# Moving VectorE and GpSimd work between the slots of a pipelined decoder block

## The diff under test

On the schedule: the reciprocals of a self-attention group stand one to a slot (25 to 28 after the group's start) where they stood two to a slot (26 and 27); the fold comes a slot later; the output projections of groups 2 and 3 come a slot earlier. GpSimd's two additions for key tile 1 stand in slots 9 and 12 in place of both in 9. In the cross attention, groups 0 to 2 take the second half of the denominator and what follows it a slot later. LN1's statistics and scalings move from slots 66 to 84 to slots 44 to 60, which hold no maxima. LN3's statistics stand one to a slot, those of the last two tiles later; the projection, its transposition and the FFN start one or two slots later. On the engines: the self attention's division, one product of 128x512, is issued by VectorE after the fourth reciprocal, where GpSimd did it.

```diff
-OUT_AT = 33
-PROJ_AT = 14
-FIRST_FFN = 19
+PROJ_AT = 15
+FIRST_FFN = 20
...
-    return OUT_AT + (k if g < 2 else k // 2)
+    return 33 + k if g < 2 else 32 + k // 2
...
+                put(at + 9, AFTER, ("sums", b, x, g, 1, 0))
+                put(at + 12, AFTER, ("sums", b, x, g, 1, 2))
+                put(at + 17, AFTER, ("sums", b, x, g, 3, 0), ("sums", b, x, g, 3, 2))
+                late = 1 if x == CA and g < G - 1 else 0
                 put(at + 19, AFTER, ("denom", b, x, g, 0))
-                put(at + 22, AFTER, ("denom", b, x, g, 1))
-                put(at + 23, AFTER, ("den_copy", b, x, g))
+                put(at + 22 + late, AFTER, ("denom", b, x, g, 1))
+                put(at + 23 + late, AFTER, ("den_copy", b, x, g))
                 if x == SA:
                     for q in range(T):
-                        put(at + 26 + q // 2, OTHER, ("divide", b, g, q))
-                    put(at + 29, OTHER, ("fold", b, g))
+                        put(at + 25 + q, OTHER, ("divide", b, g, q))
+                    put(at + 30, OTHER, ("fold", b, g))
...
-                    put(at + 25, OTHER, ("back_d", b, g))
-                    put(at + 26, OTHER, ("back_r", b, g), ("back_o", b, g))
-                    put(at + 27, OTHER, ("back_add", b, g))
+                    put(at + 25 + late, OTHER, ("back_d", b, g))
+                    put(at + 26 + late, OTHER, ("back_r", b, g), ("back_o", b, g))
+                    put(at + 27 + late, OTHER, ("back_add", b, g))
...
             for t in range(T):
-                put(mid_slot(b, 2 + 2 * t), OTHER, ("stats", 1, b + 1, t))
-            put(mid_slot(b, 9), OTHER, ("rstd", 1, b + 1, (0, 1, 2, 3)))
+                put(sa_slot(b, 44 + t), OTHER, ("stats", 1, b + 1, t))
+            put(sa_slot(b, 48), OTHER, ("rstd", 1, b + 1, (0, 1, 2, 3)))
             for t in range(T):
-                put(mid_slot(b, 11 + 3 * t), OTHER, ("scale", 1, b + 1, t))
+                put(sa_slot(b, 51 + 3 * t), OTHER, ("scale", 1, b + 1, t))
...
-                put(at + KD + 1, OTHER, ("proj_t", b + 1, t))
-                put(at + KD + 2, UNIT, ("proj_lo", b + 1, t))
+                put(at + KD + 2, OTHER, ("proj_t", b + 1, t))
+                put(at + KD + 4, UNIT, ("proj_lo", b + 1, t))
             for g in range(G):
-                at = max(PROJ_AT + KD * T + 3, UNITS * (g + 1) + 1)
+                at = max(PROJ_AT + KD * T + 4, UNITS * (g + 1) + 1)
...
         at = ca_slot(b, UNITS * 3 + 29)
-        for half in (0, 1):
-            put(at + 2 * half, OTHER, ("stats", 3, b, 2 * half), ("stats", 3, b, 2 * half + 1),
-                ("rstd", 3, b, (2 * half, 2 * half + 1)))
+        for t, later in enumerate((0, 1, 10, 14)):
+            put(at + later, OTHER, ("stats", 3, b, t))
+        put(at + 1, OTHER, ("rstd", 3, b, (0, 1)))
+        put(at + 14, OTHER, ("rstd", 3, b, (2, 3)))
         for t in (0, 1):
-            put(at + 2 + t, OTHER, ("scale", 3, b, t))
-            put(at + 4 + t, OTHER, ("norm", 3, b, t))
-            put(at + 5 + t, OTHER, ("norm_lo", 3, b, t))
+            put(at + 3 + t, OTHER, ("scale", 3, b, t))
+            put(at + 5 + t, OTHER, ("norm", 3, b, t))
+            put(at + 6 + t, OTHER, ("norm_lo", 3, b, t))
...
                     nc.vector.reciprocal(den[:, P * q:P * (q + 1)], den[:, P * q:P * (q + 1)]).then_inc(inverted, 1)
+                    if q == T - 1:
+                        u = use(b, SA, g)
+                        dve.wait_ge(inverted, T * (G * b + g + 1))
+                        dve.wait_ge(attn_out, u + 1)
+                        need(dve, div_used, u)
+                        nc.vector.tensor_tensor(attn_div[:], attn_raw[:, g % 2, :], den[:], ALU.mult).then_inc(div_done, 1)
...
-                elif kind == "values" and step[4] % 2:
-                    _, b, x_, g, kt = step
+                elif kind == "sums":
+                    _, b, x_, g, kt, j = step
                     pool.wait_ge(values_done, T * use(b, x_, g) + kt + 1)
-                    for j in (0, 2):
-                        nc.gpsimd.tensor_tensor(probs[:, kt, j:j + 2], probs[:, kt - 1, j:j + 2],
-                                                probs[:, kt, j:j + 2], ALU.add).then_inc(sums, 1)
-                elif kind == "divide" and step[3] == T - 1:
-                    _, b, g, _ = step
-                    u = use(b, SA, g)
-                    pool.wait_ge(inverted, T * (G * b + g + 1))
-                    pool.wait_ge(attn_out, u + 1)
-                    need(pool, div_used, u)
-                    nc.gpsimd.tensor_tensor(attn_div[:], attn_raw[:, g % 2, :], den[:], ALU.mult).then_inc(div_done, 1)
+                    nc.gpsimd.tensor_tensor(probs[:, kt, j:j + 2], probs[:, kt - 1, j:j + 2],
+                                            probs[:, kt, j:j + 2], ALU.add).then_inc(sums, 1)
```

## What the kernel has to compute

```python
def _layernorm(x, axis=-1, eps=1e-05):
    m = jnp.mean(x, axis=axis, keepdims=True)
    v = jnp.var(x, axis=axis, keepdims=True)
    return (x - m) / jnp.sqrt(v + eps)

# self attention: q = k = v = p
p = jnp.einsum('bsd,ed->bse', x, Wv) + bv
scores = jnp.einsum('bhqd,bhkd->bhqk', q, k) / math.sqrt(dk)
attn = jax.nn.softmax(scores, axis=-1)
out = jnp.einsum('bhqk,bhkd->bhqd', attn, v)
return jnp.einsum('bsd,ed->bse', out, Wo) + bo

# cross attention: memory gives keys and values
logits = jnp.einsum('bhqd,bhkd->bhqk', Q, Kh) + b
logits = logits + MASK_VALUE * (1.0 - valid)[:, None, None, :]
weights = jax.nn.softmax(logits, axis=-1)
out = jnp.einsum('bhqk,bhkd->bhqd', weights, Vh)

# FFN, hidden size 1536
h = jax.nn.silu(gate) * up
return jnp.einsum('bsh,dh->bsd', h, wd)

x = x + _L0_attn_ref(_layernorm(x), ...)
x = x + _L0_xattn_ref(ctx_2048, _layernorm(x), ...)
x = x + _L0_ffn_ref(_layernorm(x), ...)
```

## Where the time went without the edit

| | before |
|---|---|
| time, median of 3 runs | 1973.59 us (1972.45 to 1975.52) |
| the profiled execution: time / span | 1972.14 / 1970.3 us |
| granted TensorE clock, mean | 0.96 |
| TensorE (PE) busy | 1748.3 us, 89% |
| VectorE (DVE) busy | 1237.5 us, 63% |
| ScalarE (ACT) busy | 906.1 us, 46% |
| GpSimd (POOL) busy | 948.8 us, 48% |
| the chain that ended last | PE 58%, DVE 21%, POOL 10%, ACT 4%, issue 4%, DMA 2% |

### Its profile

How to read it: one execution, slowest core, us unless ns; L and a number is a source line. 1 busy time by engine, 2 the same in 40 slices (tenths; PEclk the granted TensorE clock), 3 DMA queues, 4 the chain that set the end, 5 groups by cost and what they waited for, 6 DMA issues and landing times.

```text
span 1970.3 us, 34665 instructions
## 1 busy us (share of the span) xinstructions
PE 1748.3 (89%) x13632; PEld 873.5 (44%) x13632; DVE 1237.5 (63%) x2155; ACT 906.1 (46%) x1807; POOL 948.8 (48%) x730
## 2 busy tenths in 40 slices
PE   3886989899898998999999998989989999899979
PEld 2231335453454435553355533555345542555246
DVE  3656667575667657585674757667575756747433
ACT  1462555335552455524653355524555245542632
POOL 1252366524664256633665246643467326662542
PEclk9686999999999999999999999999999999999989
DMA  4732061102401034110511124110341104211000
GB/s 132 155 119 87 9 135 28 45 27 41 114 24 45 20 53 111 35 32 11 114 55 41 27 38 116 29 45 20 49 106 29 42 17 76 66 35 28 12 1 22
DMA packets 109396, 107.86 MB, mean 55 GB/s; under 512 B 38297, under 2 KB 87833, under 8 KB 108209
## 3 DMA queue, kind: packets, MB, share of 16 engines
q1 hardware_dynamic: 107186, 105.37, 22.3%
q10 hardware_dynamic: 2048, 0.27, 0.1%
HBM read 46.58 MB, written 8.41 MB: 28 GB/s over the span
## 4 chain that ended last, share of the span: by engine, by line
PE 58%; DVE 21%; POOL 10%; ACT 4%; issue 4%; DMA 2%; SPq 1%; DVEq 0%; POOLq 0%; ACTq 0%
PE score_a L627 9%; PE work L738 9%; DVE negmax L952 8%; POOL probs L1046 8%; PE score_b L643 7%; PE work L721 6%; PE attn L655 6%; PE attn L661 5%; PE work L704 5%; PE work L676 5%; PE work L600 5%; DVE den L958 4%; DVE hraw L998 2%; DVE th L994 2%; PE work L588 1%
## 5 line engine op out<-in xcount | busy, mean ns | idle before, releaser
L952 DVE TENSOR_REDUCE negmax<-score_a 128x1 f32<-128x512 f32 x1024 | 682.3, 685 | 381.1 <-PE score_a L627 375.2
L1046 POOL TENSOR_TENSOR probs<-probs 128x1024 f32<-128x1024 f32 x256 | 598.2, 2357 | 548.1 <-PE attn L655 360.5
L803 ACT ACTIVATE probs<-score_b 128x512 f32<-128x512 f32 x1024 | 594.9, 598 | 511.7 <-PE score_b L643 504.3
L627 PE MATMUL score_a<-k_stack,q_stack 99*128 99x512 f16 (+1 forms) x1024 | 409.1, 401 | 97.8 <-DVE negmax L952 77.8
L643 PE MATMUL score_b<-q_stack,k_stack 100*128 100x512 f16 (+1 forms) x1024 | 397.0, 390 | 20.6 <-ACT probs L803 18.2
L627 PEld LDWEIGHTS score_a<-k_stack,q_stack 99*128 99x128 f16 (+1 forms) x1024 | 100.4, 98 | 328.1 <-DVE negmax L952 234.8
L1072 POOL TENSOR_TENSOR hid<-hraw,hid 128x256 f16<-128x256 f32 x192 | 134.6, 701 | 225.9 <-ACT hid L848 225.8
L738 PE MATMUL work<-wd,hid 128*128 128x512 f16 x768 | 188.7, 391 | 22.0 <-DVE hraw L998 22.0
L721 PE MATMUL work<-x3T,wg 128*128 128x256 f16 x1536 | 200.9, 274 | 5.6 <-DVE x3T L928 5.6
L721 PE MATMUL work<-x3T,wu 128*128 128x256 f16 x1536 | 200.3, 273 | 0.0
L721 PEld LDWEIGHTS work<-x3T,wg 128*128 128x128 f16 x1536 | 149.2, 98 | 56.7 <-issue 18.0
(11 more groups left out here) (75 smaller groups left out, 1417.4 us busy)
## 6 DMA issues: line engine op xcount, KB each, us to landing
k_stack<-pqT SPq DMA_DIRECT2D x192, 128.0 KB
q_stack<-pqT SPq DMA_DIRECT2D x96, 128.0 KB
xin<-in_x SPq DMA_DIRECT2D x32, 256.0 KB, 7.7
res<-in_x SPq DMA_DIRECT2D x8, 1024.0 KB, 5.4
v_ctx<-in_ctx SPq DMA_DIRECT2D x8, 1024.0 KB, 6.1
keyT<-in_ctx_kT SPq DMA_DIRECT2D x32, 256.0 KB, 3.4
out<-res SPq DMA_DIRECT2D x32, 256.0 KB, 2.0
q_stack<-actT SPq DMA_DIRECT2D x96, 64.0 KB
```

The lines of the kernel that those rows point to most:

```text
L627: nc.tensor.matmul(score_a[:, n % 2, :], q_stack[0:K_MAX[x_], g, j, P * t:P * (t + 1)], k_stack[0:K_MAX[x_], g, j, :], start=True, stop=Tr ...
L803: nc.scalar.activation(probs[:, kt, j, :], score_b[:, n % 2, :], ACT.Exp, scale=(1.0 / (SP_ * SP_ * DH ** 0.5), 1.0 / CA_SCORE)[x_]).then_ ...
L952: nc.vector.tensor_reduce(negmax[:, g % 2, T * j + t:T * j + t + 1], score_a[:, n % 2, :], AX_X, ALU.max, negate=True).then_inc(max_done, 1)
L1046: nc.gpsimd.tensor_tensor(probs[:, kt, j:j + 2], probs[:, kt - 1, j:j + 2], probs[:, kt, j:j + 2], ALU.add).then_inc(sums, 1)
```

## A guess before measuring

TensorE was taken to bound the kernel, busy 1748.3 of 1970.3 us, much of the rest being waits for engines on crowded slots. 15 + 12 + 8 - 6 - 5 = 24 us less gave 1950 us, range 1930 to 1974 us.

## On the chip

About level: a run takes 0.46% more time than it did.

| | before | after |
|---|---|---|
| time, median of 6 runs each | 1973.62 us (1972.45 to 1975.90) | 1983.80 us (1979.35 to 1985.94) |
| ratio after / before, 95% interval | | 1.0046 (1.0032 to 1.0060) |
| span of the profiled execution | 1970.3 us | 1983.6 us |
| granted TensorE clock, mean | 0.96 | 0.949 |
| TensorE busy / not busy | 1748.3 / 222.0 us | 1759.0 / 224.6 us |

The kernel became slower, by 10.2 us. Of the 13.3 us between the two spans, 10.7 us are TensorE's own busy time, with the same 13632 matmuls, at a lower mean clock; only 2.6 us are more time not busy (not busy is span minus busy). So the sum of TensorE's holes hardly changed, but they are other holes, and the clock is lower behind some of them.

A forecast was written before the change was run, and what follows sets the result against it.

The forecast's parts named there:

- Moving LN1 and spreading the reciprocals takes 15 us off the score matmuls' wait for maxima: Score matmuls waiting for maxima, 77.8 us in 102 waits: LN1 leaves VectorE's full stretch, reciprocals no longer paired; 15 us gained.
- the full stretch: From 860 to 880 us VectorE was read as full, 19.46 of 20 us; LN1's work was to leave it.
- The down projection's wait of 22.0 us shrinks by 12 us: FFN's down projection behind VectorE and GpSimd: split additions and no GpSimd division bring the residue earlier; 12 of 22.0 us gained.
- The later cross denominators hide 8 us: Row sums behind GpSimd's additions: the cross attention's second denominators, a slot later, should hide 8 of 17.0 us.
- The division takes VectorE 0.68 us and costs 6 us: VectorE takes 32 divisions at 0.68 us, 22 us of work, mostly beside other TensorE matmuls; 6 us charged.
- The output projection's narrowed lead costs 5 us, at worst 32 us: Output projection of groups 2 and 3 starts a slot earlier, its input is folded a slot later; 5 us charged.
- The rival: Narrowed lead becomes some 2 us wait at each of 16 output projections, 32 us against half the gains; slower, chance 0.14.

## Review

### Why the prediction was wrong

The forecast was 24 us faster; the kernel became 10.2 us slower (1983.80 against 1973.62 us). The main cause: the change holds parts worth about 47 us and three parts that cost 58 us. The costs are the self attention's division on VectorE (25.9 us come back when only that is undone), the next sequence's projection, residues and stack loads one to three slots later (20.1 us back when undone; 21.1 us lost when put alone into the kernel before), and two of LN1's scalings in slots 57 and 60 (12.8 us back when moved to 66 and 68). With all three undone the kernel took 1925.73 us. The forecast had 15 + 12 + 8 - 5 = 30 us for the parts that were worth 47, and 6 us for the three that cost 58.

Point by point:

- *Moving LN1 and spreading the reciprocals takes 15 us off the score matmuls' wait for maxima.* The wait fell from 77.8 to 60.4 us, but the size is partly luck: with the division back on GpSimd it was 51.9 us, so the other moves gave some 26 us and the division took 8.5 back; no run separates LN1 from the reciprocals. The reading of the full stretch did not hold. Only two of LN1's scalings, 1.5 us, stood between 860 and 880 us, and VectorE was busy in that stretch of the sequence for 18.74 of 20 us after, 19.46 before. And LN1's new slots were not free of cost: two of the scalings there cost 12.8 us.
- *The down projection's wait of 22.0 us shrinks by 12 us.* This step failed. That wait fell to 0.5 us, but the output projection of group 2 and the transpositions of LN3 now wait for the PSUM banks of gate and up: 17.3 and 11.5 us, for the same VectorE products. A wait that has moved was counted as one removed, 12 us of gain where 28.8 + 0.5 - 22.0 = 7.3 us of waits were added. The 11.5 us went with the scalings and the division put back, the output projection's wait did not: 17.8 us were left, some 2.5 us a sequence where the down projection had waited 3.1. That it comes from the FFN's later and the output projection's earlier slot is likely, but no run moved these back.
- *The later cross denominators hide 8 us.* The wait at the row sums fell only from 17.0 to 15.5 us, and the sum hides two movements (told apart by the order of the row sums, 16 matmuls to a group). In the cross attention, where all of the 17.0 us stood, it fell to 9.2 us, which looks like the forecast's 8 us; but the projection's later slots alone took it to 13.7 us, and with the projection back in its old slots it was 12.5 us. So some 4.5 us may be the later denominators' work. In the self attention 6.3 us of such waits are new, and the prediction has no term for them.
- *The division takes VectorE 0.68 us and costs 6 us.* This step failed most: 25.9 us came back with it on GpSimd. It took 1.24 us on average and up to 2.05 us, because GpSimd adds in the same slot; the 0.68 us came from a product that reads one operand from PSUM, which kept 0.68 us beside GpSimd's additions. With GpSimd's addition moved out of that slot each division took 0.69 us, but the kernel became 8.1 us slower still: LN1's scalings rose from 990 to 1328 ns and the row sums waited 9.4 us longer. So how much of the 25.9 us is the holding, and how much the division's place in VectorE's queue, stays open. The Trainium skill, "SBUF — State Buffer", section "SBUF: two separate sides", states that a VectorE instruction with two SBUF inputs and a GpSimd instruction that reads SBUF exclude each other, and that the one that starts later is held until the other ends; the trace agrees, as the division that began at 781.52 us ended 0.56 us after the addition it met.
- *The output projection's narrowed lead costs 5 us, at worst 32 us.* Waits of the output projection for the folded input came to 2.3 us, so this was not the way in which the time came out slower. (With the division on GpSimd they were 11.0 us.) The rival's 1985 us lies next to the measured time by chance: its own terms, 35/2 us of gains against 32 and 6 us, give 20.5 us slower, some 1994 us.
- *Not in the sum at all:* the projection's later slots. Their end is a DMA that the next sequence's first score matmul needs. Before, the load was issued 8.97 us ahead of that matmul and had about 1.2 us to spare; after, its lead was 4.65 us, and about 3.3 us of wait appeared in each of 7 sequences. The later slots alone, in the kernel before, gave about 1.7 us each, 12.0 of the 21.1 us that they cost; the rest stood in other waits and in TensorE's busy time.
- *Not in the sum either:* the clock. TensorE's busy time rose by 10.7 us for the same matmuls; three stretches of 10 us with new holes had a granted clock of 0.66 to 0.83. Undoing the division, the projection's slots or the scalings alone each brought busy time back, to 1746.2, 1748.1 and 1748.9 us. So a hole can cost more than its length. It need not: before, a wait of 3.07 us was followed by a clock of 1.00, and which holes cost the clock stays open.

### What to carry to other kernels

A schedule change is a set of moves, and each has its own price: list every step that moves, those the headline leaves out too, and for each that ends in a DMA look up how long before its reader it was issued; 1.2 us of slack does not bear a lead that shrinks by 4.3 us. Ahead of moving a product to VectorE, see what GpSimd does in that slot and whether both operands lie in SBUF, and take its price from a product with the same operands. When a wait on a shared bank goes from one reader, ask who takes the bank next.

### What the runs showed of the hardware

A float32 product of 128x512 with both operands in SBUF took VectorE 0.69 us where GpSimd's addition was moved away and up to 2.05 us where it added; with one operand in PSUM it took 0.68 us beside such an addition. GpSimd's additions of 128x1024 stayed at 2.36 us, while a smaller addition that began during the held division took 1.71 us, where their median is 1.28. LN1's scaling, one SBUF operand and two scalars, was held in the same way: 2.22 us beside an addition, 0.54 us without. A score matmul that waited for its stack began 7.76 and 7.73 us after the load's first issue, in two kernels.
